# Summing the states of a selective scan by accumulating fp32 transposes, with five state buffers and a new order

## The edit

- The sum over the 16 states of a chunk is no longer a matmul with the identity as stationary and the states as moving operand. For each of the four images the states are the stationary operand and the identity moves, as a transpose in fp32 that accumulates in PSUM, so that the sum stands turned: tokens on the partitions, channels in the free dimension.
- Once per chunk ScalarE copies the turned sum to SBUF (`yt`), TensorE turns it back with four transposes into another bank (`yback`), and VectorE's `ysum` reads that bank.
- `STBUF` is 5 instead of 6; the memory freed takes the turned sum.
- The first four rows of B of part 0 are spread by TensorE, with a column of the identity sent to all columns as the stationary operand, and copied by ScalarE (`brow0`). Part 0 so loads seven groups of rows by DMA instead of eight.
- The table AT is new throughout. Three of its streams are shown.

```diff
@@ -47,7 +47,7 @@
 CU, KU, QU = 128 // N, 4, 4
 ROWS = 4
 NB = N // ROWS
-XBUF, STBUF, RATES = 4, 6, 3
+XBUF, STBUF, RATES = 4, 5, 3
 UBANK, YBANK = RATES, RATES + 1
 POOLED = (3, 9, 14)
 
@@ -119,7 +119,11 @@
 
 
 def rows_steps(s):
-    return [("rows", s, k) for k in range(2 * NB)]
+    return [("rows", s, k) for k in range(s == 0, 2 * NB)]
+
+
+def spread_steps():
+    return [step for n in range(ROWS) for step in (("spread", n), ("brow0", n))]
 
 
 def gate_steps(s):
@@ -140,7 +144,7 @@
         if s % 2 == 0:
             steps.append(("ext", i))
         steps += [("cmul", i), ("ssum", i)]
-    return steps + [("ysum", s, c), ("gated", s, c)] + [("glast", s, c)] * (s % 2)
+    return steps + [("yt", s, c), ("yback", s, c), ("ysum", s, c), ("gated", s, c)] + [("glast", s, c)] * (s % 2)
 
 
 def back_steps(g, p):
@@ -156,7 +160,7 @@
 
 def streams():
 
-    found = dict(setup=setup_steps(), quant=quant_steps())
+    found = dict(setup=setup_steps(), quant=quant_steps(), spread=spread_steps())
     for g in range(NG):
         for p in range(4):
             found[f"front{g}{p}"], found[f"back{g}{p}"] = front_steps(g, p), back_steps(g, p)
...
-    front02=[21, 79, 93, 95, 100, 105, 113, 114, 135, 150, 164, 209, 213, 218, 227, 228, 229, 230, 231, 232, 243, 251, 257, 262, 274, 264, 282, 279, 283, 292, 296, 307, 309, 311, 312, 317, 332, 335, 355],
+    front02=[14, 68, 124, 151, 152, 174, 175, 183, 188, 203, 204, 222, 235, 236, 241, 242, 252, 253, 255, 256, 258, 263, 275, 286, 304, 289, 306, 308, 309, 321, 325, 356, 357, 364, 378, 393, 417, 446, 471],
...
-    mixer0=[238, 240, 246, 252, 239, 244, 247, 253, 241, 245, 248, 254, 255, 256, 297, 263, 275, 417, 426, 420, 430],
+    mixer0=[227, 229, 237, 246, 228, 230, 238, 247, 231, 232, 239, 248, 249, 250, 291, 260, 265, 318, 338, 319, 340],
...
-    rows0=[299, 300, 323, 364, 377, 391, 421, 436],
+    rows0=[292, 293, 333, 359, 382, 398, 433],
...
@@ -225,7 +230,7 @@
     x0tok=["x0ln"], x0tr=["x0turn"], k0=["k0copy"], v0=["v0gate"], gate=["gsig"], a=["amask"], b=["bmask"], trab=["arow", "brow"], m=["mm"],
     ratepick=["ratediag"], rategather=["rate0"], qtot=["qmean"], tok=["embed"], tr1=["turn1"], sc=["mask"], ao=["asum"], tr2=["turn2"], hid=["gelu"], fo=["h2"], tr3=["turn3"],
     inp=["tap", "conv"], tsm=["ts"], dtp=["soft"], ginp=["sg"],
-    op=["h3"], qt=["qturn"], q2t=["q2turn"], out=["o"])
+    op=["h3"], qt=["qturn"], q2t=["q2turn"], out=["o"], yback=["ysum"], spread=["brow0"])
 
 
 TILED = ("tok", "fo", "op")
@@ -265,7 +270,7 @@
             elif name == "ssum":
                 s, c, n = unit(key[0])
                 if n == 0:
-                    use(("y", s, c), YBANK, [("ysum", s, c)])
+                    use(("y", s, c), YBANK, [("yt", s, c)])
             else:
                 old = ("x0tok", "x0tr", "k0", "v0", "gate", "a", "b", "trab", "m", "ratepick", "rategather", "qtot")
                 banks = SETUP_BANKS if name in old else ALL_BANKS if tables < at < begun or at > ended else SIDE_BANKS
@@ -318,7 +323,13 @@
             return x_loaded[p % 2], 16 * (1 + 2 * g + p // 2)
 
         def row_ready(s, which, n):
-            return row_loaded[2 * (n // ROWS) + which], 16 * (s + 1)
+            if s == 0 and which == 0 and n < ROWS:
+                return done("brow0", n)
+            return row_loaded[2 * (n // ROWS) + which], 16 * (s + (which == 1 or n >= ROWS))
+
+        def tables_read():
+
+            return [done("qw", 1, 2), done("m", J - 2), done("arow", J * NR - 1), done("brow", J * NR - 1), done("rate0")]
 
         def emptied(*key):
 
@@ -386,11 +397,11 @@
 
         SLOT = GB * (LONG + 1)
         WIDE = GB * LONG
-        SSM_WORDS = 2 * IC * WIDE + 3 * IC * WIDE + 2 * WIDE + 2 * N * WIDE + STBUF * SLOT + UNITS * GB
+        SSM_WORDS = 2 * IC * WIDE + 3 * IC * WIDE + 2 * WIDE + GB * 128 + 2 * N * WIDE + STBUF * SLOT + UNITS * GB
         ssm_mem = sb("ssm_mem", [128, SSM_WORDS])
         cs = Carve(ssm_mem)
         hh, sg, yg = cs(128, [2, IC, WIDE]), cs(128, [IC, WIDE]), cs(128, [IC, WIDE])
-        us = cs(128, [WIDE])
+        us, yturn = cs(128, [WIDE]), cs(LONG, [GB, 128])
         dt, tsT = cs(128, [IC, WIDE]), cs(PROWS, [WIDE])
         bc, st, carry = cs(128, [2, N, WIDE]), cs(128, [STBUF, SLOT]), cs(128, [UNITS, GB])
         scratch = nc.dram_tensor("rows_scratch", (NS, 2 * N, WIDE), F32, kind="Internal").ap()
@@ -470,14 +481,11 @@
 
                     s, k = key
                     q, which = divmod(k, 2)
-                    if q == 0 and which == 0:
+                    if k == (s == 0):
                         sp.wait_ge(*done("save", s))
                         if s == 0:
-                            sp.wait_ge(*done("qw", 1, 2))
-                            sp.wait_ge(*done("m", J - 2))
-                            sp.wait_ge(*done("arow", J * NR - 1))
-                            sp.wait_ge(*done("brow", J * NR - 1))
-                            sp.wait_ge(*done("rate0"))
+                            for w in tables_read():
+                                sp.wait_ge(*w)
                     if s:
                         for i in range(last_unit(s - 1, IC - 1) - N + ROWS * q + 1, last_unit(s - 1, IC - 1) - N + ROWS * (q + 1) + 1):
                             sp.wait_ge(*done("cmul" if which else product(i), i))
@@ -684,6 +692,13 @@
                         pe.wait_ge(*done("silu", s, c))
                         mm = pe.matmul(ps(name, s)[0:PROWS, 0:width(s)], wxp[:, c, :], hh[:, s % 2, c, 0:width(s)], start=c == 0, stop=c == IC - 1)
                     mm.then_inc(sems[name], 1)
+                elif name == "spread":
+
+                    n, = key
+                    ready(name, n)
+                    pe.wait_ge(*done("ts", 0))
+                    pe.matmul(ps(name, n)[:, 0:width(0)], ident[0:PROWS, BROW + n:BROW + n + 1].to_broadcast([PROWS, 128]), tsT[0:PROWS, 0:width(0)],
+                              start=True, stop=True).then_inc(sems[name], 1)
                 elif name == "dtp":
                     s, c = key
                     ready(name, s, c)
@@ -696,7 +711,18 @@
                     if n == 0:
                         ready("y", s, c)
                     pe.wait_ge(*done("cmul", i))
-                    pe.matmul(images(bank[:, YBANK, :], s), ident[:], carried(st[:, i % STBUF, :], s)[:, :, 1:], start=n == 0, stop=n == N - 1).then_inc(sems[name], 1)
+                    turned = bank[0:LEN[s % 2], YBANK, :].rearrange("t (b c) -> t b c", b=GB)
+                    for b in range(GB):
+                        mm = pe.matmul(turned[:, b, :], carried(st[:, i % STBUF, :], s)[:, b, 1:], ident[:], start=n == b == 0, stop=n == N - 1, is_transpose=True, skip_group_check=True)
+                    mm.then_inc(sems[name], 1)
+                elif name == "yback":
+
+                    s, c = key
+                    ready(name, s, c)
+                    pe.wait_ge(*done("yt", s, c))
+                    for b in range(GB):
+                        mm = pe.transpose(images(ps(name, s, c), s)[:, b, :], yturn[0:LEN[s % 2], b, :], ident[0:LEN[s % 2], 0:LEN[s % 2]])
+                    mm.then_inc(sems[name], 1)
                 elif name == "op":
                     g, p, j = key
                     a = PAIRS[p][0]
@@ -853,6 +879,14 @@
                         act.wait_ge(*done("save", s - 1))
                         act.wait_ge(*done("dtp", s - 1, IC - 1))
                     act.activation(tsT[:, 0:width(s)], ps("tsm", s)[0:PROWS, 0:width(s)], ACT.Identity, bias=ident[0:PROWS, R:R + 1]).then_inc(sems[name], 1)
+                elif name == "brow0":
+
+                    n, = key
+                    act.wait_ge(*done("spread", n))
+                    if n == 0:
+                        for w in tables_read():
+                            act.wait_ge(*w)
+                    act.activation(bc[:, 0, n, 0:width(0)], ps("spread", n)[:, 0:width(0)], ACT.Copy).then_inc(sems[name], 1)
                 elif name == "soft":
 
                     s, c = key
@@ -888,6 +922,13 @@
                     for w in emptied(name, s, c):
                         act.wait_ge(*w)
                     act.activation(bank[:, UBANK, 0:width(s)], us[:, 0:width(s)], ACT.Copy).then_inc(sems[name], 1)
+                elif name == "yt":
+
+                    s, c = key
+                    act.wait_ge(*done("ssum", last_unit(s, c)))
+                    if s or c:
+                        act.wait_ge(*done("yback", *((s, c - 1) if c else (s - 1, IC - 1))))
+                    act.activation(yturn[0:LEN[s % 2]].rearrange("t b c -> t (b c)"), bank[0:LEN[s % 2], YBANK, :], ACT.Copy).then_inc(sems[name], 1)
                 elif name == "ext":
 
                     i, = key
@@ -1106,7 +1147,7 @@
                     s, c, n = unit(i)
                     if n == 0:
                         dve.wait_ge(*done("u", s, c))
-                    if c == 0 and n % ROWS == 0:
```

(30 more changed lines are left out.)

54 lines of the change are left out of this document (15 added, 39 removed).

## The computation

```python
def _L1_attn_ref(...):
    ...
    h = silu(h + conv_b[None, :, None])
    ssm_p = jnp.einsum('bis,ei->bse', h, x_proj_w)
    ts, Bm, Cm = jnp.split(ssm_p, [R, R + N], axis=-1)
    dt = jax.nn.softplus(jnp.einsum('bsr,ir->bsi', ts, dt_proj_w) + dt_proj_b)
    dt = dt.transpose(0, 2, 1)
    dt = dt.at[:, :, -1].multiply(alpha[None, :])
    A = -jnp.exp(A_log.astype(jnp.float32))
    dA = jnp.exp(A[None, :, None, :] * dt[:, :, :, None])
    dBu = dt[:, :, :, None] * Bm[:, None, :, :] * h[:, :, :, None]

    def step(state, xs):
        dA_t, dBu_t, C_t = xs
        state = dA_t * state + dBu_t
        y = jnp.einsum('bin,bn->bi', state, C_t)
        return (state, y)
    ...
    y = (y + h * D[None, :, None]) * silu(gate)
    y = y.at[:, :, -1].multiply(feature_gating[None, :])
    return jnp.einsum('bis,di->bsd', y, out_proj_w)

h = _L0_tok_ref(x, L0_tok_W)
h = h + _L0_attn_ref(_layernorm(h, axis=-1), ...)
h = h + _L0_ffn_ref(_layernorm(h, axis=-1), ...)
h = h + _L1_attn_ref(_layernorm(h, axis=-1), ...)
h = h + _L1_ffn_ref(_layernorm(h, axis=-1), ...)
```

## Baseline

| | before |
|---|---|
| time, median of 3 runs | 497.46 us (496.41 to 498.51) |
| profiled execution, its own time | 498.97 us |
| span of the profile, slowest core | 497.2 us (cores: 487.8 to 497.2) |
| TensorE matmuls busy | 427.2 us (86%) |
| VectorE busy | 391.4 us (79%) |
| ScalarE busy | 346.8 us (70%) |
| GpSimd busy | 332.2 us (67%) |
| mean granted TensorE clock, dies | 0.931 and 0.935 |

### Profiler output for the unedited kernel

One profiled execution on the slowest core, in us unless ns is written; L12 is line 12 of the kernel. 1 busy time (PEld: TensorE's weight loads), 2 busy tenths in 40 slices (PEclk: granted clock), 3 DMA queues, 4 the chain that ended last, 5 costly groups with the idle time before them and its releaser, 6 DMA issues. The chain is left out here.

```text
span 497.2 us, 6912 instructions; the slowest of 8 cores (487.8 to 497.2 us)
## 1 busy us (share of the span) xinstructions
PE 427.2 (86%) x1941; PEld 297.3 (60%) x1941; DVE 391.4 (79%) x767; ACT 346.8 (70%) x751; POOL 332.2 (67%) x498
## 2 busy tenths in 40 slices
PE   2699999999999998999998998797778768787755
PEld 2598999978864645667665766363333336354524
DVE  0314451761999999999999999999998999997663
ACT  0124425358889785979799795878768998876465
POOL 0000011412487898999867869998979999988883
PEclk9989999999999999999999999899969989858656
DMA  7995101006960003850003930000445000000001
GB/s 204 208 185 157 58 1 57 1 0 158 274 251 1 1 3 105 174 167 0 2 0 117 314 167 2 1 0 5 144 134 167 0 2 0 15 15 1 21 0 50
DMA packets 18120, 39.30 MB, mean 79 GB/s; under 512 B 3633, under 2 KB 13521, under 8 KB 17986
## 3 DMA queue, kind: packets, MB, share of 16 engines
q1 hardware_dynamic: 16354, 38.65, 27.7%
q10 hardware_dynamic: 1728, 0.21, 0.6%
HBM read 37.45 MB, written 1.40 MB: 78 GB/s over the span
## 5 line engine op out<-in xcount | busy, mean ns | idle before, releaser
L1268 POOL TENSOR_TENSOR ssm_mem<-ssm_mem 128x448 f32<-128x448 f32 (+1 forms) x192 | 177.9, 945 | 26.5 <-ACT ssm_mem L896 14.4
L699 PE MATMUL bank<-ssm_mem,ident 128*128 128x448 f32 (+1 forms) x384 | 166.1, 547 | 29.2 <-POOL ssm_mem L1268 21.6
L1125 DVE TENSOR_TENSOR_SCAN ssm_mem<-bank,ssm_mem 128x452 f32<-128x452 f32 (+1 forms) x192 | 179.8, 964 | 1.7 <-ACT bank L883 0.7
L699 PEld LDWEIGHTS bank<-ssm_mem,ident 128*128 128x128 f32 x384 | 69.4, 202 | 93.6 <-POOL ssm_mem L1268 60.1
L883 ACT ACTIVATE bank<-ssm_mem,amat 128x448 f32<-128x448 f32 (+1 forms) x192 | 108.5, 579 | 12.4 <-DVE ssm_mem L1125 10.1
L1113 DVE TENSOR_TENSOR ssm_mem<-bank,ssm_mem 128x448 f32<-128x448 f32 (+1 forms) x156 | 82.3, 547 | 2.4 <-ACT bank L890 1.3
L1212 POOL TENSOR_TENSOR small<-small,nhalf 112x2 f32<-112x2 f32 (+1 forms) x24 | 17.6, 734 | 65.5 <-DVE small L1053 65.5
L1257 POOL TENSOR_TENSOR ssm_mem<-ssm_mem 128x448 f32<-128x448 f32 (+1 forms) x36 | 36.5, 1014 | 7.9 <-PE bank L699 6.2
L643 PE MATMUL bank<-xT,wfi 96*128 96x224 f32 (+1 forms) x192 | 35.8, 335 | 1.8 <-ACT xT L817 1.4
L672 PE MATMUL bank<-xT,winp 96*128 96x448 f32 (+1 forms) x96 | 36.6, 511 | 0.2 <-DVE xln L1079 0.2
L883 ACT ACT_TABLE_LOAD x28 | 35.9, 1283 | 0.5
(11 more groups left out here) (154 smaller groups left out, 711.0 us busy)
## 6 DMA issues: line engine op xcount, KB each, us to landing
ssm_mem<-rows_scratch SPq DMA_DIRECT2D x16, 896.0 KB, 12.8
ssm_mem<-rows_scratch SPq DMA_DIRECT2D x16, 672.0 KB, 5.4
front_mem<-in_xt SPq DMA_DIRECT2D x6, 672.0 KB, 8.3
out_tiles<-h SPq DMA_DIRECT2D x6, 168.0 KB, 2.1
ssm_mem<-in_q_in SPq DMA_DIRECT2D x1, 768.0 KB, 18.7
front_mem<-in_xt SPq DMA_DIRECT2D x2, 336.0 KB, 14.1
ssm_mem<-in_x0t SPq DMA_DIRECT2D x1, 588.0 KB, 6.4
wtok<-in_w_tok SPq DMA_DIRECT2D x1, 576.0 KB, 7.3
```

What stands on the lines that cost most here:

```text
L699: pe.matmul(images(bank[:, YBANK, :], s), ident[:], carried(st[:, i % STBUF, :], s)[:, :, 1:], start=n == 0, stop=n == N - 1).then_inc(sem ...
L1125: dve.tensor_tensor_scan(st[:, i % STBUF, 0:n], bank[:, i % RATES, 0:n], st[:, i % STBUF, 0:n], 0.0, ALU.mult, ALU.add).then_inc(sems[name ...
L1268: pool.tensor_tensor(part, part, images(bc[:, 1, n, :], s), ALU.mult).then_inc(sems[name], 1)
```

## Measured

The kernel now needs 1.9% more time.

| | before | after |
|---|---|---|
| time, median of 6 runs | 496.94 us (495.98 to 500.97) | 507.34 us (505.31 to 512.11) |
| ratio of the times | | 1.0193 (95% interval 1.0155 to 1.0231) |
| profiled execution, its own time | 498.97 us | 505.31 us |
| span of the slowest core | 497.2 us | 503.5 us |
| TensorE / VectorE / ScalarE / GpSimd busy | 427.2 / 391.4 / 346.8 / 332.2 us | 407.5 / 396.4 / 352.9 / 330.0 us |

What follows compares the result with a forecast made beforehand. VectorE was taken to bound the kernel where the change acts. From 497.5 us, 6 off for the earlier start, 1 added back and 0.5 off for less waiting on TensorE gave 492 us, range 484 to 500.

Steps and rivals of the forecast that it cites:

- That VectorE bounds the scans: From 125 to 450 us VectorE limits the kernel, with about 6 us idle in 325.
- That the scans begin about 6 us earlier: VectorE's busy stretch, starting at about 125 us before, was to begin about 6 us sooner.
- That the stretch would be as full as before: VectorE's busy stretch of products and scans was to stay as full as before, once begun sooner.
- The price of the sums: On TensorE, four transposes at 0.65 us replace a 0.97 us sum, freeing some 30 us; almost none shortens the scans.
- The clock: Some lower TensorE clock, already 0.64 after 450 us, may together with five state buffers take back another 1 us.
- The steps per chunk: The turn back adds an eviction and four transposes per chunk, about 1.2 us at the last chunk's end, partly hidden.
- The buffer and the sum: Five state buffers and lower TensorE clock may cost 1 us; the sum was 497.5 - 6 + 1 - 0.5.
- The strongest way to the other side: Five buffers and stricter order cost VectorE 0.05 us per unit, 10 us over 192, about 502 us; slower: chance 0.16.

## Looking back

### Why the prediction was wrong

**The main cause.** VectorE stands idle longer between the first and the last scan (14.9 us instead of 6.3), and what the new order wins at the start of the scans is lost in them. They began 7.1 us earlier, but took 335.3 us instead of 324.2, and the end behind them 2.9 us more (medians over the cores). The new order does this without the new steps: with it and the rows of B spread by TensorE alone, all else as before, VectorE was idle for 23.1 us, the scans took 343.3 us and the kernel 518.1 us. So do the new steps per chunk without the new order (scans of 340.6 us or more). What either costs depends on the other, so neither has a single price. The measured ratios to the kernel before:

| | sums by matmul | sums by transposes, with the steps per chunk |
|---|---|---|
| old order, six buffers | 1 (1.031 with a copy per chunk) | 1.036 to 1.041, in three placings of the steps |
| new order, six buffers | 1.037 (1.034 with a copy per chunk) | 1.010 |
| new order, five buffers | 1.045 or more (521.7 us, with a copy per chunk) | 1.019, the change as made |

Either half by itself makes the kernel slower by 3.6% or more, the two together by 1.0%, and the buffer given up by another 0.9%. Taken in one sequence, 18 us is lost by the new order, 12 us won back by the transposes, and 4.5 us lost by the buffer; in the other, 18 us is lost by them and their steps and 13 us won back by the new order. (The kernels with transposes and six buffers, and the one with a copy per chunk, leave out a table to make room and multiply by other weights instead, at the same duration.)

**That VectorE bounds the scans: right.** Its scans kept their duration (962 and 960 ns), and the time followed how full it was: it was busy 98% of the stretch before and 95% after.

**That the scans begin about 6 us earlier: right.** The median over the cores went from 123.9 to 116.8 us, and GpSimd's first product no longer waits for the DMA, where it had waited 1.52 us.

**That the stretch would be as full as before: this step failed.** It took 335.3 us instead of 324.2. On the slowest core VectorE was idle for 340 - 322.3 = 17.7 us in it, where it had been 325.2 - 318.7 = 6.5; the medians over the cores are 14.9 and 6.3. The named waits on that core are 7.1 us for sums that free a state buffer and 5.6 us for exponentials, against 1.2 and 0.7; on the medians over the cores both kinds grew too (sums 1.1 to 5.2 us, exponentials and carried states 1.0 to 6.6). The first went away with a sixth buffer. The second stayed (6.1 us), and with the new order and none of the new steps per chunk it was 11.2 us, so the order alone brings such waits. In the old order, steps inserted per chunk bring them too (2.3 to 10.7 us on the slowest cores). Of the 5.6 us, 3.3 came at the start, 1.24 just ahead of the first scan and 2.1 in the 21 us behind it, each wait behind a load of a function table by ScalarE (1.28 us): the scans could have begun earlier still, but their exponentials were late. VectorE also has 3.6 us more work in the stretch (322.3 against 318.7), of which 1.7 us had lain ahead of the first scan before (47.3 us busy there, 45.6 after), and some operations on SBUF alone last longer. One group, the product with the gain, took 1206 ns against 649 on average:

```profile
L1189 DVE TENSOR_TENSOR front_mem<-front_mem,gin 112x384 f32<-112x384 f32 x6 | 7.2, 1206 | 0.0
```

Before:

```profile
L1148 DVE TENSOR_TENSOR front_mem<-front_mem,gin 112x384 f32<-112x384 f32 x6 | 3.9, 649 | 0.3 <-ACT front_mem L823 0.3
```

One of the six, of 2.95 us, makes up most of it. After the scans two took 0.54 and 0.55 us; of the four slower ones three ended 0.4 us behind the end of a GpSimd product, here at 430.80 us after one that ended at 429.12 + 1.27 = 430.39, and at 321.00 us after one that ended at 320.59:

```profile
427.85 2.95 DVE L1189 TENSOR_TENSOR front_mem<-front_mem,gin 112x384 f32<-112x384 f32 x1
...
429.12 1.27 POOL L1345 TENSOR_TENSOR front_mem<-front_mem,gout 112x512 f32<-112x512 f32 x1
```
```profile
319.45 1.14 POOL L1298 TENSOR_TENSOR ssm_mem<-ssm_mem 128x448 f32<-128x448 f32 x1
319.50 1.50 DVE L1189 TENSOR_TENSOR front_mem<-front_mem,gin 112x384 f32<-112x384 f32 x1
```

The Trainium skill's page "SBUF — State Buffer", section "SBUF: two separate sides", says that VectorE and GpSimd share one pair of ports as an exclusive lock, and that a VectorE instruction with two SBUF inputs and a GpSimd one that reads SBUF hold each other up. These times agree; no run here isolates the lock.

**The price of the sums: right in size.** An estimate of 0.65 us for the four transposes of a long unit stood against 0.60 us measured at full clock (a matmul sum: 0.91), or 0.70 us over all clocks. The long sums freed 92.7 - 67.0 = 25.7 us of TensorE, where 30 was forecast. What was missed is that it matters: with six buffers in the new order the transposes saved 11.6 us, where "almost none" was forecast. The likely reason, argued and not isolated, is that sums that come late hold state buffers even while VectorE looks full.

**The clock: right in direction, its cost not settled.** From 300 to 450 us it fell from 0.89 to 0.76, between the levels 1.2 and 2.4 GHz. All kernels here with transposes had core means of 0.84 to 0.90, all with matmul sums 0.90 to 0.95. The Trainium skill's page "TensorE: Matmul & The Clock Gate", section "PE-mode transpose", says that transpose mode doesn't count as TensorE being busy in the same way. The means of these kernels agree; yet from 130 to 245 us, where 41.81 of TensorE's 100.62 busy us were sums by transposes, the clock stayed at 1.00. In the new order the lower clock was no net loss: the kernel with matmul sums at the higher clock was slower (516.4 against 504.8 us). With a small plain matmul added to the changed kernel ahead of each sum in the second half, TensorE was 94% busy in the last quarter of the scans at a clock of 0.59, VectorE waited 36.0 us for sums, and the kernel took 536.0 us: there its time does bind.

**The steps per chunk: put at the wrong place.** The forecast had a cost only at the last chunk's end, up to 1.2 us. There they cost nothing that shows: with the copy and the turn back in the old order, the time from the last scan to the end was 46.1 us, where it had been 46.2. The 2.9 us more of the changed kernel belong to the new order, which took 52.1 us there with neither step. The cost lies between the chunks: in the old order the copy per chunk, with the step behind it placed later, cost 15 us in all. At one chunk's end TensorE waited 4.27 us for ScalarE to empty the one bank of the sum, and VectorE 3.10 us behind it.

**The buffer and the sum.** The sum had 1 us for the turn back, five buffers and the lower clock together, though up to 1.2 us was named for the first and 1 for the others; the buffer alone cost 4.5 us by the ratios, 2.6 by the plain medians.

**The strongest way to the other side was what happened.** It was put as 0.05 us more waiting per unit, about 10 us; VectorE's idle time in the stretch grew by 11.2 us on the slowest core, or 0.058 us per unit, and by 8.6 us in the medians. It had been given a chance of 0.16, too low for a kernel whose busiest engine had no more than 6 us of idle time in that stretch.

What stays open is which places of the new order cost the 19 us by which it lengthened the stretch with the old steps: the waits are many and short, the largest named one 11.2 us in 12 pieces. The spread rows of B were not tried apart from the order.

### What to carry to other kernels

Where one engine is 98% busy in a static order over five engines, don't price a change by that engine's own work: ask how much slack its suppliers have, because an inserted step can cost more than it lasts: twelve copies of 0.5 us, with the step behind them placed later, cost 15 us here. Price a new order and a new operation by running each alone and both together, and don't add the parts: here the transposes were worth 12 us in the new order and nothing in the old one. Read what an earlier start of the bound stretch brings from the length of that stretch and the idle time in it: 7.1 us was won at its start here, and 11.1 us lost in it.

### What was not expected of the hardware

- Fp32 transposes accumulate in PSUM over 16 units at 0.60 us for four at full clock (128 columns each), whether a unit had 112 or 84 tokens; a matmul with the identity took 0.91 us for 448 elements a partition and 0.71 us for 336.
- A TensorE that was 94% busy with transposes and small plain matmuls (64 rows by 64 columns) was granted a clock of 0.59 over 91 us, while one 94% busy with large matmuls and matmul sums (108.60 of 115 us, in the new order alone) had 0.97. In these two stretches the busy share doesn't tell the clocks apart.
- One state buffer fewer cost 0.9% with transposes, and 5 us or more with matmul sums (521.7 us, the lowest run with five, against 516.4).
- A VectorE product of two SBUF operands, 0.55 us at its fastest, took 2.95 us beside GpSimd products on SBUF.
